# Statistics of x2 and first choice of experts change places in VectorE's order

## The edit

Two steps trade tiles.

For the groups q = 0 to 11 the statistics move from tile 3 of group q+2 to tile 0 of group q+3, and the first choice moves from tile 0 of group q+3 to tile 3 of group q+2. Scale, shift, second choice, places and index stay where they were; the instructions themselves are the same. The four last groups are not touched.

More of the change, by code:

```diff
@@ L95, in route_plan @@
         if q < GROUPS - 4:
-            for step, when in zip(steps, ((g, 1), (g, 2), (g, 3), (g + 1, 0), (g + 1, 1), (g + 1, 0), (g + 1, 1),
+            for step, when in zip(steps, ((g, 1), (g, 2), (g + 1, 0), (g + 1, 0), (g + 1, 1), (g, 3), (g + 1, 1),
                                           (g + 1, 2), (g + 1, 2))):
```

## The program it belongs to

```
x = L0_attn_hidden
x = x + _layernorm(_L0_attn_ref(_layernorm(x), ...))        # front, scan, gate, projection
x = x + _layernorm(_L0_ffn_ref(_layernorm(x), ...))         # x here is x2 of the kernel

# in _L0_ffn_ref
logits = einsum('bsd,de->bse', input, Wg)
probs = softmax(logits)
top_vals, top_idx = top_k(probs, 2)                         # first and second choice
...
out = sum over the two chosen experts of score * (relu(x @ W1 + b1) @ W2 + b2)
```

## Baseline

| What | Before |
|---|---|
| median of 3 runs | 912.4 us |
| profiled execution, its time and its span | 919.87 us, 917.6 us |
| mean granted TensorE clock, share of full | 0.963 |
| busy share PE, DVE, ACT, POOL | 89%, 82%, 72%, 58% |
| chain that ended last, largest shares | DVE 33%, PE 22%, issue 21%, POOL 13%; DVE `chosen` (L1297) alone 2% |
| statistics of x2, per group | 4 x 273 ns + 4 x 148 ns (means) |
| first choice, per group, means of its six instructions | 178, 317, 310, 186, 927, 875 ns |
| L1297 and L1299 of these, shortest, median, longest | 191, 478, 2225 ns; 191, 650, 2137 ns |

### One profiled run, no edit

One profiled execution on the slowest core, in us unless ns is written; L12 is line 12 of the kernel. 1 busy time (PEld: TensorE's weight loads), 2 busy tenths in 40 slices (PEclk: granted clock), 3 DMA queues, 4 the chain that ended last, 5 costly groups with the idle time before them and its releaser, 6 DMA issues.

```text
span 917.6 us, 25190 instructions
## 1 busy us (share of the span) xinstructions
PE 814.8 (89%) x8010; PEld 687.9 (75%) x8010; DVE 755.6 (82%) x2278; ACT 664.9 (72%) x1623; POOL 533.2 (58%) x1034
## 2 busy tenths in 40 slices
PE   3699999999999999999999999997879899999990
PEld 2487788777777777777777777775668799999990
DVE  4677888999989899998989999888767678888881
ACT  3678888777878778787877878774456568777771
POOL 4244453455556556555745655563464877777785
PEclk9899999999999999999999999999859989999995
DMA  6200000010102012030103000000144466667640
GB/s 189 38 4 4 3 4 11 7 33 9 44 9 58 16 59 66 24 90 9 28 17 87 14 8 11 10 12 14 49 121 119 125 179 186 181 177 191 180 117 0
DMA packets 60299, 57.44 MB, mean 63 GB/s; under 512 B 17863, under 2 KB 43997, under 8 KB 60171
## 3 DMA queue, kind: packets, MB, share of 16 engines
q1 hardware_dynamic: 55211, 47.27, 20.0%
q0 software_dynamic: 4960, 8.58, 2.8%
HBM read 44.14 MB, written 19.99 MB: 70 GB/s over the span
## 4 chain that ended last, share of the span: by engine, by line
DVE 33%; PE 22%; issue 21%; POOL 13%; DMA 3%; SPq 3%; ACT 3%; POOLq 1%; DVEq 0%; another core or an unknown queue 0%; ACTq 0%
POOL out_dram L2249 6%; PE bank L878 5%; DVE mg L1050 5%; DVE xt L788 5%; POOL moe_y L2244 4%; DVE state L1077 2%; DMA rows<-csplit 2%; PE bank L675 2%; DVE y L1062 2%; PE bank L862 2%; DVE ob L1103 2%; SPq L1726 2%; DVE y L1059 2%; PE bank L950 2%; DVE chosen L1297 2%
## 5 line engine op out<-in xcount | busy, mean ns | idle before, releaser
L1041 POOL TENSOR_TENSOR y<-y,zt 128x256 f32<-128x256 f32 x64 | 46.8, 732 | 185.4 <-issue 91.8
L962 ACT ACTIVATE m<-bank 128x512 f32<-128x512 f32 x128 | 69.2, 592 | 79.3 <-PE bank L864 79.2
L675 PE MATMUL bank<-thi,whi 128*128 128x512 f32 x224 | 105.2, 469 | 15.7 <-DVE cs L812 8.3
L2156 PE MATMUL bank<-moe_w,moe_hid 128*128 x728 | 109.3, 280 | 0.1
L2249 POOL DMA_INDIRECT out_dram<-moe_y,moe_token x91 | 91.3, 1003 | 19.7 <-issue 11.1
L2119 PE MATMUL bank<-moe_h_turned,moe_w_now 128*128 128x128 f32 x728 | 100.7, 283 | 0.1
L1050 DVE TENSOR_TENSOR mg<-bank,m 128x512 f32<-128x512 f32 x128 | 82.4, 685 | 20.2 <-PE bank L878 19.5
L2156 PEld LDWEIGHTS bank<-moe_w,moe_hid 128*128 128x128 f32 x728 | 98.4, 196 | 0.3 <-issue 0.2
L2119 PEld LDWEIGHTS bank<-moe_h_turned,moe_w_now 128*128 128x128 f32 x728 | 92.2, 198 | 0.7 <-issue 0.7
L677 PE MATMUL bank<-thi,wlo 128*128 128x512 f32 x224 | 89.6, 400 | 0.0
L676 PE MATMUL bank<-tlo,whi 128*128 128x512 f32 x224 | 89.4, 399 | 0.0
(11 more groups left out here) (260 smaller groups left out, 2369.7 us busy)
## 6 DMA issues: line engine op xcount, KB each, us to landing
moe_w_now<-pair_weights SPq DMA_DIRECT2D x91, 259.0 KB
moe_block_in<-pair_rows SPq DMA_DIRECT2D x91, 66.5 KB, 2.6
pair_weights<-in_L_ffn_W_dram SPq DMA_DIRECT2D x31, 128.0 KB
parts<-csplit SPq DMA_DIRECT2D x128, 4.0 KB
rows<-csplit SPq DMA_DIRECT2D x128, 4.0 KB
pair_rows<-spare_row SPq DMA_DIRECT2D x29, 66.5 KB
out_dram<-moe_y,moe_token POOLq DMA_INDIRECT x91
pair_rows<-xall,row_index POOLq DMA_INDIRECT x64, 2.6
```

Of the source, the lines that this page charges most:

```text
L675: PE.matmul(bank[:], whi[:, w], thi[:], start=True, stop=False)
L2156: mm = PE.matmul(o, hid[:, u % HID, k, n, :], w2[:, bass.ds(e, 1), n, :].rearrange("p o d -> p (o d)"), start=False, stop=n == FB - 1, ski ...
```

## Forecast, written ahead of the run

VectorE was taken as fullest engine, with TensorE almost never idle, so both paths were followed. Tile 0's 2.2 us over 12 groups (26 us) was capped by dta to 5 us: 908 us, between 897 and 914 us.

## On the chip

Run time stayed within half a per cent, down by 0.36%.

The changed kernel takes 908.16 us (median of 20 runs, 905.46 to 912.12), the kernel before beside it 910.4 us (20 runs). The ratio is 0.9964, 95% interval 0.9950 to 0.9979: 3.3 us less, between 1.9 and 4.6 us.

What follows compares the result with a forecast made beforehand.

Steps and rivals of the forecast that it cites:

- The first choice shrinks from 3.3 to about 1.3 us in tile 3: Tile 3, where GpSimd idles 4.16 us: the choice runs undisturbed, six steps of some 0.2 us, instead of 3.3 us.
- Tile 3 has room for it: Tile 3 grows by about 0.2 us, covered by the 0.67 us VectorE waits ahead of its next scores.
- 12 times 2.2 us make 26 us: Tile 0 on VectorE: shrinks by 3.3 - 1.1 = 2.2 us a group, 26 us over 12 groups if nothing capped it.
- dta caps this at 0.1 us in one group and 0.7 us in the next: Start of tile 1: dtv waits for ScalarE's dta, leaving 0.4 us for a mean group, 5 us over 12 groups.
- 908 us: Whole kernel: predicted time, between 897 and 914 us; chance 0.70 within 1%, 0.22 faster by over 1%.
- The rest becomes a wait ahead of dtv: Tile 1 on VectorE: what remains of the 26 us after the 5 us gain becomes waiting ahead of dtv.
- The way to the other side, 930 us by a stretched choice in tile 3: Tile 3: choice stays 3.3 us, delaying y, GpSimd's gate and TensorE's state products: 930 us; slower by over 1%: 0.08.

## Looking back

### Why the prediction was right, point by point

**Main cause.** The change took 2.1 to 2.6 us from VectorE's tile 0 in a group (from tile 0's scores to the start of `y`: 6.5 and 7.1 us in two groups before, 4.5 us after), but only 0.41 us of it shortened the group. The next tile begins on VectorE with `dtv`, which waits for ScalarE's `dta`; that waits for TensorE; and TensorE in tile 0 stands still for 0.67 us until GpSimd, behind a scatter of tokens, has made `xw`. Two runs show that this chain is the cap. With only the scatter of tile 0 put behind `xw`, the changed kernel took 900.5 us instead of 908.2 (ratio to the kernel before 0.988 instead of 0.996), and TensorE's wait was gone. The same move without the change gained nothing (914.6 us, 0.3% more than before): there `dtv` came from VectorE's own work, 1.6 us after `dta`. The two latest paths were nearly equal, and the change shortened one of them.

**The first choice shrinks from 3.3 to about 1.3 us in tile 3.** Right: in one group its six instructions run there from 389.57 to about 390.9 us, and the two worst went from means of 927 and 875 to 192 ns. In tile 0 they had ended when a run of GpSimd's operations ended. When GpSimd's order was changed in the kernel before, the stretch moved to two other instructions of the choice (1304 and 610 ns). The Trainium skill ("SBUF — State Buffer", Who interferes with whom) says that a VectorE instruction with two inputs in SBUF contends with a GpSimd instruction that reads SBUF. The same section of the Trainium skill says that one with at most one such input does not, outside the two-port performance modes. The traces agree for the choice: its four two-input operations went from 317, 310, 927 and 875 ns to 253, 192, 192 and 192 ns, and its two reductions, with one input, kept 173 to 186 ns. The statistics keep their times in either tile too (273 to 277 and 148 to 152 ns). One input did not protect every operation: with two convolution steps moved ahead of `dtv`, a one-input tensor_scalar (L784) went from 539 to 682 ns in the mean. Whether it ran in such a mode no run shows.

**Tile 3 has room for it.** Right for the exchange: it was to grow by 0.2 us, the choice's 1.3 less the 1.1 us that the statistics take from start to end, and VectorE's wait ahead of the next scores fell from 0.53 to 0.34 us in one group. There was no room for more: with the first choice moved and the statistics left in tile 3 as well, the kernel took 923.7 us (1.4% more than before).

**12 times 2.2 us make 26 us, but dta caps this at 0.1 us in one group and 0.7 us in the next, 0.4 us in the mean, 5 us in all.** Right: those two groups became 0.11 and 0.72 us shorter, and nine groups in a row 0.41 us in the mean. That the mean of two neighbouring groups stands for all was not worked out; it holds because long and short groups alternate before the change. In all it was 3.3 us instead of 5. In the two profiled executions the twelve groups took 2.8 us less: nine of them gained, two stayed the same within 0.1 us, and one took 1.5 us more, after TensorE had waited 1.63 us and its granted clock fell to 0.66 over 5 us. This loss the prediction did not have. How often it happens in other executions is not known.

**908 us.** That it was hit within 0.2 us is partly luck. The forecast took 5 us from 912.4 us, the median of three runs; beside the changed kernel, the kernel before took 910.4 us, and the gain was smaller.

**The rest becomes a wait ahead of dtv.** Half right. About 1.0 us per group is such a wait (4.9 us in all before, 17.5 after). Another 0.85 us went into `y`'s addition, a two-input operation that moved into GpSimd's run of work in place of the choice: 0.42 us unstretched, 1.27 us in tile 0 of one group now. The prediction did not have this; where `dtv` still waits about 1.0 us for `dta` behind it, it costs nothing.

**The way to the other side, 930 us by a stretched choice in tile 3.** It did not happen, because GpSimd does stand idle there for 4.35 us.

The prediction said that `dta` hangs on TensorE and stopped there. The link behind it, TensorE's wait for GpSimd's `xw`, could have been read in the trace of before (0.68 us ahead of L950, which starts 0.10 us after `xw` ends). Once the change was in, removing it was worth more than twice the change.

### What to carry to other kernels

When two paths end within a microsecond of each other, a saving on one is worth no more than the gap to the other; read both at the point where they meet before summing a saving over all groups. A small instruction that takes ten times its shortest duration is a sign of a neighbour: moving it to where the neighbour is idle cures it, but what takes its place can be stretched in turn, so look at what will stand there. A wait is not free room either: work put into it shifts all that follows against the neighbour.

### What the runs showed of the hardware

A VectorE instruction of 128x32 elements stayed in flight for 2.21 us across the end of one GpSimd operation and two further ones (`decayed`, 0.61 us, and an addition, 1.17 us) and ended within 0.05 us of the last. It did not end in between, though each of the three was a separate instruction. In the run with convolution steps moved ahead of `dtv`, the same meeting made a VectorE instruction of tile 3 that nobody had touched (L823) 1.64 us long instead of at most 0.69 us; through a transfer this became a wait of 1.12 us on TensorE.

Between 180 and 580 us TensorE's granted clock is 1.00 throughout in the kernel before. Where it fell in that stretch in other kernels, TensorE had waited 1.1 to 1.8 us at one point just before (1.63 us in the changed kernel, 1.78 us with the first choice moved alone). But such waits often had no fall behind them: with the first choice moved alone, the clock stayed at 1.00 after a wait of 2.19 us at 199 us and after one of 1.78 us at 445 us. So the wait alone does not decide it, and what does is not shown.
